# A two-layer transformer block on 8 cores: input order, one-hot by transpose, choice of scale rows inside the convolution, one weight row prepared in attention, layer 2 reordered

**Trace summary.** How to read it: one execution, slowest core, us unless ns; L and a number is a source line. 1 busy time by engine, 2 the same in 40 slices (tenths; PEclk the granted TensorE clock), 3 DMA queues, 4 the chain that set the end, 5 groups by cost and what they waited for, 6 DMA issues and landing times.

```text
span 192.6 us, 3192 instructions; the slowest of 8 cores (190.5 to 192.7 us)
## 1 busy us (share of the span) xinstructions
PE 167.1 (87%) x1255; PEld 125.5 (65%) x1258; DVE 113.4 (59%) x211; ACT 61.4 (32%) x167; POOL 66.2 (34%) x64
## 2 busy tenths in 40 slices
PE   0089999999989999779999991499999999999993
PEld 0037688787865666449779580388777777978740
DVE  3535689736784853337916244699775978252512
ACT  2054030535673446220014153665202335020000
POOL 0564000000262588355608488640012374030300
PEclk9999999999999999999999999579999999999999
DMA  4999999999959005523712299490000000000002
GB/s 60 257 377 320 305 297 326 286 312 309 261 190 340 0 0 160 146 69 89 155 61 83 83 218 266 91 240 5 3 3 0 0 0 3 3 2 3 0 0 109
DMA packets 10531, 26.18 MB, mean 136 GB/s; under 512 B 1634, under 2 KB 5090, under 8 KB 9748
## 3 DMA queue, kind: packets, MB, share of 16 engines
q1 hardware_dynamic: 8928, 18.79, 33.9%
q0 software_dynamic: 1296, 6.85, 11.5%
q10 hardware_dynamic: 292, 0.33, 0.6%
HBM read 23.87 MB, written 2.10 MB: 135 GB/s over the span
## 4 chain that ended last, share of the span: by engine, by line
PE 79%; ACT 6%; POOL 4%; DMA 4%; DVE 3%; issue 2%; SPq 1%; DVEq 0%; ACTq 0%
PE ps L1303 17%; PE ps L1312 10%; PE ps L691 10%; PE ps L1240 8%; DMA tab<-gu_table 4%; PE ps L1248 4%; PE ps L757 4%; PE ps L1259 3%; PE ps L772 2%; PE ps L1276 2%; PE ps L795 2%; PE ps L675 2%; PE ps L807 2%; POOL vb L997 2%; PE ps L736 2%
## 5 line engine op out<-in xcount | busy, mean ns | idle before, releaser
L1303 PE MATMUL ps<-xT,gu 128*128 128x256 f32 x176 | 41.8, 395 | 7.0 <-DVE h L1176 7.0
L1303 PEld LDWEIGHTS ps<-xT,gu 128*128 128x128 f32 x176 | 35.0, 200 | 16.0 <-DVE h L1176 7.4
L351 POOL TENSOR_TENSOR prob<-prob,rsum 128x512 f32<-128x512 f32 x8 | 8.3, 1041 | 42.8 <-DVE rsum L595 42.5
L1312 PE MATMUL ps<-d,h 128*128 128x512 f32 x44 | 20.6, 601 | 0.0
L691 PE MATMUL ps<-xT,w_conv 128*128 128x256 f32 x72 | 18.7, 425 | 0.2 <-ACT xT L429 0.2
L691 PEld LDWEIGHTS ps<-xT,w_conv 128*128 128x128 f32 x72 | 15.3, 216 | 3.4 <-issue 0.5
L1171 DVE SCALAR_TENSOR_TENSOR gs<-th,ps 128x256 f32<-128x256 f32 x11 | 4.6, 419 | 20.4 <-ACT th L1056 20.2
L1240 PE MATMUL ps<-xT,w 128*128 128x128 f32 x128 | 14.8, 276 | 0.6 <-ACT xT L1060 0.6
L1240 PEld LDWEIGHTS ps<-xT,w 128*128 128x128 f32 x128 | 14.4, 192 | 1.0 <-issue 0.6
L406 ACT ACTIVATE prob<-ps,nmx 128x128 f32<-128x128 f32 x32 | 11.3, 365 | 11.3 <-DVE nmx L589 10.6
L270 DVE SCALAR_TENSOR_TENSOR gu<-pk,gu 128x1408 f32<-128x1408 uint8 x8 | 12.6, 1621 | 2.7 <-ACT gu L382 2.6
(11 more groups left out here) (144 smaller groups left out, 307.6 us busy)
## 6 DMA issues: line engine op xcount, KB each, us to landing
w<-w_in SPq DMA_DIRECT2D x3, 1024.0 KB, 10.2
w_rest<-w_rest_in SPq DMA_DIRECT2D x5, 512.0 KB, 20.4
w_conv<-w_conv_in SPq DMA_DIRECT2D x4, 576.0 KB, 8.9
qk_dram<-qk SPq DMA_DIRECT2D x8, 192.0 KB, 3.3
qb<-qk_dram SPq DMA_DIRECT2D x6, 256.0 KB, 5.5
kb<-qk_dram SPq DMA_DIRECT2D x6, 256.0 KB, 5.6
pk<-gu_packed_in SPq DMA_DIRECT2D x4, 352.0 KB, 12.6
w_rest<-w_rest_in SPq DMA_DIRECT2D x1, 1024.0 KB, 20.6
```

The costliest lines, as they stand in the source:

```text
L351: pool.tensor_tensor(pv, pv, spread(rsum[:, s % 3, :], P), ALU.mult).then_inc(prob_ready, 1)
L1303: last = pe.matmul(ps[:, MM + m % 2, up * L:(up + 1) * L], gu_tile(m, k, up), xT[:, k, :], start=(k == 0), stop=(k == KD - 1))
L1312: last = pe.matmul(ps[:, ACC + t, :], h[:, n % NH, t * P:(t + 1) * P], d[:, n, 0:D], start=(n == 0), stop=(n == FT - 1), skip_group_check= ...
```

**Timings so far.**

- time, median of 3 runs: 203.71 us (203.29 to 204.98)
- profiled execution, its own time: 194.5 us
- its span, slowest core: 192.7 us (the eight: 190.5 to 192.7)
- PE busy: 167.1 us (87%)
- DVE busy: 113.4 us (59%)
- POOL busy: 66.2 us (34%)
- ACT busy: 61.4 us (32%)
- PE's share of the chain that ended last: 79%
- mean granted TensorE clock: 0.982

**Reference program.**

```python
x = L0_attn_inputs                       # (4, 512, 512)
xn = layernorm(x)
x = x + attn0(xn) + ffn0(xn)
xn = layernorm(x)
x = x + attn1(xn) + ffn1(xn)

# attn0: convolution over 3 tokens, 512 -> 384 (q, k, v of 128); 16 heads of 64,
#        causal attention in blocks of 128 tokens, wo, then proj_w to 512
# ffn0:  xn @ W_base.T + top-2 of 8 LoRA experts of rank 16
# attn1: 32 heads of 16; the softmax runs over the 32 heads of the same token
# ffn1:  4-bit weights, dequantised by group:
#   w_gu = scales_gu[g_idx_gu] * (nibble - (zeros_gu[g_idx_gu] + 1))     # 512 x 2752
#   h = silu(x @ w_gu[:, :1376]) * (x @ w_gu[:, 1376:])
#   out = h @ w_d                        # w_d dequantised in the same way, 1376 x 512
```

**Change tried.** x's first tile is the first load of the sync queue and its third tile stands before the convolution's weights; its second tile is the second load on ScalarE's queue, behind the small index block, and the iota block and the table follow it there. The one-hot matrix is no longer made from a host-built array of index rows: VectorE compares the iota with the indices into a matrix that GpSimd has zeroed, TensorE transposes it and ScalarE copies it. All three groups of choosing matmuls stand inside the convolution, after its steps 1, 3 and 5. GpSimd starts the second gather after the reciprocal roots. The rest of the preparation of k-row 2 of `gu` moves into steps 2, 4 and 6 of the attention loop. In layer 2 GpSimd clears `vb` ahead of the low parts of q and k instead of between them, both `v_rest` come before both `v_last`; the second `value_rows` follows all eight `rest`; the tanh and gating of tiles 0 and 1 move forward, and some placing steps move back.

```diff
@@ -87,7 +87,7 @@
 GU_ROW = GU_COLS + GU_COLS // NPACK
 D_ROW = D + D // NPACK
 N_INDEX = KD + FT
-C_SHIFT, C_LOW, C_ONES, C_GROUP, C_WRAPPED, N_CONTROL = N_INDEX, N_INDEX + 1, N_INDEX + 2, N_INDEX + 3, N_INDEX + 4, N_INDEX + 5
+C_SHIFT, C_LOW, C_ONES, N_CONTROL = N_INDEX, N_INDEX + 1, N_INDEX + 2, N_INDEX + 3
 
 
 B_CONV, B_Q, B_K, B_V, B_O, B_Q1, B_K1 = 0, 3, 11, 19, 27, 28, 32
...
@@ -149,7 +149,7 @@
 
 
 def layer0(nc, ctx, at, ps, x, w_conv_in, w_rest_in, bias_f, proj_b, base_b, ident, ident_bf, causal, iota8,
-           w1_in, gu_packed_in, gu_table, gu_zeros, index_rows, d_packed_in, d_table, index_in, keep):
+           w1_in, gu_packed_in, gu_table, gu_zeros, d_packed_in, d_table, index_in, keep):
     x1, idf, w_conv, xin, w1, gu, idx, w1_loaded, w, dpk, sh, bf = (keep[n] for n in "x1 idf w_conv xin w1 gu idx w1_loaded w_rest dpk sh bf".split())
     def sem(name):
         return ctx.enter_context(nc.semaphore(name))
...
@@ -162,8 +162,8 @@
         ("har", [P, NT, AR], F32), ("hT", [P, L], F32), ("brow", [P, D], F32)))
     o, brow2, neg = at.row(at.stage + KEYS_AT + 6 * GU_COLS, (("o", [P, NPAIR, L], F32), ("brow2", [P, D], F32), ("neg", [P, HG * P], BF16)))
     tab, = at.row(at.stage + 4 * (KD * LC + 3 * L + 2 * NPAIR * L), (("tab", [P, GU_COLS // 2], F32),))
-    ir, near, same, chosen = at.row(at.stage + 4 * (KD * LC + 3 * L + 2 * NPAIR * L + 3 * HG * P + 2 * HG * P + NPAIR * L), (
-        ("ir", [P, P], I32), ("near", [P, P], F32), ("same", [P, P], F32), ("chosen", [P, P], F32)))
+    near, chosen = at.row(at.stage + 4 * (KD * LC + 3 * L + 2 * NPAIR * L + 3 * HG * P + 2 * HG * P + NPAIR * L), (
+        ("near", [P, KD, P // KD], F32), ("chosen", [P, P], F32)))
     idb = sb("idb", [P, P], BF16)
     io8 = sb("io8", [P, NT * NE])
     gf = sb("gf", [P, N_INDEX])
...
@@ -198,7 +198,7 @@
     x_in = [sem(f"x_in{t}") for t in range(NTC)]
     res_in, packed_in = sem("res_in"), [sem(f"packed_in{k}") for k in range(KD)]
     gu_in = [sem(f"gu_in{k}") for k in range(KD)]
-    rows_in, tab_in, choice_chain, group_full, group_out = (sem(n) for n in "rows_in tab_in choice_chain group_full group_out".split())
+    iota_in, tab_in, choice_chain, group_full, group_out = (sem(n) for n in "iota_in tab_in choice_chain group_full group_out".split())
     zeroed, kh_zeroed, mhalf_set, brow_ready = sem("zeroed"), sem("kh_zeroed"), sem("mhalf_set"), sem("brow_ready")
     index_chain, index_ready, gu_nib, gu_z_turned, gu_z_split, gu_sum = (
         sem(n) for n in "index_chain index_ready gu_nib gu_z_turned gu_z_split gu_sum".split())
...
@@ -215,7 +215,7 @@
     hT_full, hT_ready, a_ready = sem("hT_full"), sem("hT_ready"), sem("a_ready")
     res_ready, base_full, x1_ready, st1_done = sem("res_ready"), keep["base_full"], sem("x1_ready"), keep["st1_done"]
 
-    N_CONST = 4
+    N_CONST = 3
 
     S_ROUTER = (0, 1, 2, 3, 4, 5)
     R_STEPS = 13
...
@@ -225,8 +225,7 @@
 
     SELECTED = 2
     GROUPS = ((0, 512), (512, 1024), (1024, GU_COLS // 2))
-    CHOICE = ((XT, XT + 1, XT + 2, XT + 3), (MM, MM + 1, BASE, BASE + 1), (XT, XT + 1, XT + 2, XT + 3))
-    GROUP_AFTER = 2
+    GROUP_AFTER = (1, 3, 5)
     S_GATHER = {1: 3}
     S_RESIDUAL = 4
     S_ADAPTERS = 7
...
@@ -283,20 +282,18 @@
         def packed(k):
             sp.dma_start(pk[:, k, :], gu_packed_in[:, k * GU_COLS // 4:(k + 1) * GU_COLS // 4]).then_inc(packed_in[k], 16)
 
-        sp.dma_start(sh[:], index_in).then_inc(index_loaded, 16)
         sp.dma_start(xin[0:P, 0, :], x[0:P, :]).then_inc(x_in[0], 16)
-        for r in range(KD):
-            sp.dma_start(tab[P // KD * r:P // KD * r + G_GU, :], gu_table[:, r % 2 * GU_COLS // 2:(r % 2 + 1) * GU_COLS // 2]).then_inc(tab_in, 16)
         sp.dma_start(idf[:], ident).then_inc(ident_in, 16)
-        sp.dma_start(w_conv[:, 0:CONV_LOAD], w_conv_in[:, 0:CONV_LOAD]).then_inc(conv_in[0], 16)
-        for n in range(1, N_CONV_LOADS):
+        t = NTC - 1
+        sp.dma_start(xin[0:tile_rows(t), t, :], x[t * P:t * P + tile_rows(t), :]).then_inc(x_in[t], 16)
+        for n in range(N_CONV_LOADS):
             c = slice(n * CONV_LOAD, (n + 1) * CONV_LOAD)
             sp.dma_start(w_conv[:, c], w_conv_in[:, c]).then_inc(conv_in[n], 16)
-            packed(n - 1)
+            if n < KD - 1:
+                packed(n)
         sp.dma_start(bf[:], bias_f).then_inc(const_in, 16)
         sp.dma_start(idb[:], ident_bf).then_inc(const_in, 16)
         sp.dma_start(neg[:], causal).then_inc(const_in, 16)
-        sp.dma_start(io8[:], iota8).then_inc(const_in, 16)
 
         def rest(n):
             c = slice(*REST_LOADS[n])
...
@@ -332,13 +329,15 @@
 
         pool.memset(mv[:], 0.0).then_inc(zeroed, 1)
         pool.memset(mhalf[:], -0.5).then_inc(mhalf_set, 1)
-        pool.wait_ge(mhalf_set, 1)
+        pool.memset(near[:], 0.0).then_inc(mhalf_set, 1)
+        pool.wait_ge(mhalf_set, 2)
         pool.wait_ge(index_ready, 1)
-        for k in range(SELECTED):
-            gather(k)
+        gather(0)
         for n, c in enumerate((slice(0, 1), slice(1, NTC))):
             pool.wait_ge(ve_ready, n + 1)
             pool.tensor_tensor(rstd[:, c], veps[:, c], mhalf[:, c], ALU.pow).then_inc(rstd_ready, 1)
+        for k in range(1, SELECTED):
+            gather(k)
         pool.wait_ge(xn_ready, NTC)
         for half in range(2):
             pool.memset(kh[half * DH0:(half + 1) * DH0, :, 1 - half, :], 0.0).then_inc(kh_zeroed, 1)
...
@@ -379,7 +378,7 @@
             for r in range(KD):
                 c = r % 2 * GU_COLS // 2
                 act.wait_ge(group_full, KD * n + r + 1)
-                act.activation(gu[:, r // 2, c + first:c + end], ps[:, CHOICE[n][r], 0:end - first], ACT.Copy).then_inc(group_out, 1)
+                act.activation(gu[:, r // 2, c + first:c + end], ps[:, XT + r, 0:end - first], ACT.Copy).then_inc(group_out, 1)
 
         def bias(col, r=slice(0, P)):
             return bf[r, col:col + 1]
...
@@ -415,11 +414,13 @@
                 act.activation(o[:, 2 * hg + hp, c], ps[:, AV, hp * L + c.start:hp * L + c.stop], ACT.Identity,
                                bias=bias(B_V + 2 * hg + hp)).then_inc(o_ready, 1)
 
-        act.dma_start(ir[:], index_rows).then_inc(rows_in, 16)
-        for t in range(1, NTC):
-            act.dma_start(xin[0:tile_rows(t), t, :], x[t * P:t * P + tile_rows(t), :]).then_inc(x_in[t], 16)
-        for n in range(2):
-            spread_out(n)
+        act.dma_start(sh[:], index_in).then_inc(index_loaded, 16)
+        act.dma_start(xin[0:P, 1, :], x[P:2 * P, :]).then_inc(x_in[1], 16)
+        act.dma_start(io8[:], iota8).then_inc(iota_in, 16)
+        for r in range(KD):
+            act.dma_start(tab[P // KD * r:P // KD * r + G_GU, :], gu_table[:, r % 2 * GU_COLS // 2:(r % 2 + 1) * GU_COLS // 2]).then_inc(tab_in, 16)
+        act.wait_ge(choice_chain, 2)
+        act.activation(chosen[:], ps[:, XT, 0:P], ACT.Copy).then_inc(choice_chain, 1)
         def projected(t):
             act.wait_ge(wo_done, t + 1)
             act.activation(a[:, t * P:(t + 1) * P], ps[:, mm_bank("wo"), t * P:(t + 1) * P], ACT.Identity, bias=bias(B_O)).then_inc(a_ready, 1)
...
@@ -427,7 +428,8 @@
         for k in range(0, KD, 2):
             act.wait_ge(xt_done, k + 1)
             act.activation(xT[:, k, :], ps[:, XT + k, 0:LC], ACT.Copy).then_inc(xT_act, 1)
-        spread_out(2)
+        for n in range(len(GROUPS)):
+            spread_out(n)
         act.wait_ge(const_in, 16 * N_CONST)
         for m in range(3):
             act.wait_ge(conv_full, m + 1)
...
@@ -491,16 +493,13 @@
                 dve.tensor_scalar(v, v, mv[0:tile_rows(t), t, 0:1], rstd[0:tile_rows(t), t:t + 1], ALU.subtract, ALU.mult).then_inc(xn_ready, 1)
 
         def choose():
-            group, wrapped = (sh[:, n:n + 1].bitcast(F32) for n in (C_GROUP, C_WRAPPED))
-            dve.wait_ge(index_loaded, 16)
-            dve.wait_ge(rows_in, 16)
-            dve.tensor_copy(near[:], ir[:]).then_inc(choice_chain, 1)
-            dve.wait_ge(choice_chain, 1)
-            dve.tensor_scalar(near[:], near[:], float(-G_GU), float(G_GU - 1), ALU.max, ALU.min).then_inc(choice_chain, 1)
-            dve.wait_ge(choice_chain, 2)
-            dve.tensor_scalar(same[:], near[:], group, None, ALU.is_equal).then_inc(choice_chain, 1)
-            dve.wait_ge(choice_chain, 3)
-            dve.scalar_tensor_tensor(chosen[:], near[:], wrapped, same[:], ALU.is_equal, ALU.add).then_inc(choice_chain, 1)
+            dve.wait_ge(iota_in, 16)
+            dve.wait_ge(index_chain, I_STEPS)
+            dve.wait_ge(mhalf_set, 2)
+            groups = io8[:].rearrange("p (t e) -> p t e", t=NT)[:, :, 0:G_GU]
+            for k in range(SELECTED):
+                e = dve.tensor_scalar(near[:, 2 * k:2 * k + 2, 0:G_GU], groups, gf[:, k:k + 1], None, ALU.is_equal)
+            e.then_inc(choice_chain, 1)
 
         def indices():
 
...
@@ -616,8 +615,8 @@
 
         keep["tile_steps"] = (tile_sum, tile_moments)
 
+        indices()
         choose()
```

(78 more changed lines are left out.)

**Effect.** Slower: a run takes 4.1% more time than it did.

The changed kernel takes 212.65 us (median of 10 runs, 211.48 to 213.71) beside 204.41 us for the kernel before on the same chip: a ratio of 1.0407, 95% interval 1.0345 to 1.047. It is slower, where 194.5 us was forecast.

The account below looks back on a forecast made before the run. TensorE was taken to bound the kernel. Layer 2 -9.5, VectorE work given back +1.0, the start -1.2 and attention +0.5 summed to -9.2 us, so 194.5 us, range 191.5 to 198.5.

Parts of the forecast that it names:

- The forecast gain of layer 2: Layer 2's gate-up tiles: the 7.0 us wait and 2.5 us of slow clock both go, 9.5 us saved.
- the wait for the first gated tile: Layer 2, between gate-up tiles 1 and 2: TensorE's 7.0 us wait goes, tile 0 being gated before tile 1 ends.
- the slow clock behind it: Layer 2, the two tiles after that wait: the slow clock's extra 2.5 us goes too.
- the VectorE work that had filled the wait: Layer 2: this work now runs beside busy tiles and may give back 1 us.
- taking the memsets out of the chain of low parts: Layer 2, GpSimd's q, k and v parts: without memsets between, tile 0 is gated earlier; part of the 9.5 us.
- The start: Convolution begins near 13 us, 3.9 us earlier; two choosing groups inside cost 1.15 us each; net gain 1.2 us.
- Attention: Layer 1's attention loop: TensorE's base products cover most of k-row 2's scalings and splits, at a cost of 0.5 us.
- The way to a slower end: VectorE in attention and ScalarE's copies delay TensorE, first gated tile still late: 206 us; slower by over 1% given 0.03.

Follow-up runs that it names:

- the second set of runs: The changed kernel run again as it is, beside the kernel before: 213.07 us against 205.04.

**Why the prediction was wrong.**

The change was forecast to make the kernel 9.2 us faster, and it made it 8.2 us slower. The forecast gain of layer 2 did not come, and two losses came in its place, of 3.9 to 5.9 us and of some 4 us. "Undisturbed cores" are those with a granted clock above 0.93; on them the kernel before took 191.7 us and the changed one 200.8.

The main cause of the slower kernel: GpSimd's eight memsets of `vb` were put in one block, the block runs from 95.8 to 103.1 us on core 2, and the VectorE operation that unpacks the down weight starts inside it. It takes 7.34 us instead of 1.00. VectorE's copy of layer 2's turned input stands behind it, and TensorE waits 4.0 us for that copy. The block alone, put into the kernel before, made it 3.9 us slower (199.06 against 195.15 us, ratio 1.0205, 1.0177 to 1.0234), with the same operation at 7.34 us; taken out of the changed kernel, it brought the mean span of undisturbed cores from 200.8 down to 195.9 us. In the changed kernel with k-row 2 prepared ahead of attention again, the same step took the time from 204.93 down to 199.07 us on one chip. The Trainium skill, page "SBUF — State Buffer", section "Who interferes with whom", states that a `tensor_scalar` on VectorE in a 2-port mode and a GpSimd instruction use one port pair and that the later one blocks fully. The trace agrees in kind, though it does not name the mode that the operation ran in; in extent it shows more, since VectorE was kept out not for one memset but until the last of eight had ended.

The second cause lies in layer 1's attention, which takes 4.3 us longer. With the memsets between the low parts again and k-row 2 prepared ahead of attention again, the kernel was still 3.9 us slower than before (199.07 against 195.15 us), and attention still took 4.3 us longer.

The steps of the prediction, in its order:

- That the wait for the first gated tile (7.0 us) would go was right: it is in no trace with the new order. That 9.5 us would be saved by it was wrong, and it is the step that cost the sum most. The prediction followed the gated tile and not the next thing that tile 3 hands over to, the scores, which need k back from DRAM. In the kernel before, the last of k's loads was issued at 124.9 us on core 2 and landed at 131.3, and the scores ran at 132.8; from that landing to the scores it was 1.1 to 1.9 us on the eight cores, so the scores could not begin more than that earlier unless k came sooner. With layer 2's new order alone, memsets left where they were, TensorE came to the scores early and waited 8.5 us, and over the ten microseconds in which it took up work again its clock was 0.58. The scores began 0.9 us earlier in the mean (130.9 against 131.8), and the end came 0.9 us later (189.5 against 188.6). The wait and the slow clock behind it moved by two tiles, from behind tile 1 to behind tile 3, and were not removed. What the VectorE work that had filled the wait would give back, taken at 1 us, cannot be told apart, as the gain that it was to lessen did not come.
- That taking the memsets out of the chain of low parts could only help was the other failure. It was asked what they held up where they stood, not what they would stand beside after the move. A row of the kernel before had the answer: the unpacking began at 95.7 us, just where GpSimd's gathers had ended. The move was not needed either, as the wait for the first gated tile went with the memsets left in place.
- The start: the convolution was forecast 3.9 us earlier and came 2.8 us earlier in the mean (13.3 against 16.1; 4.5 on core 2). After the choosing matmuls inside it (1.07 us for each group of 512 columns where 1.15 was taken) its end was 0.6 us earlier, where 1.2 was forecast: the right mechanism, half the size. The prediction did not look at the iota block, which is now third on ScalarE's queue and which VectorE waits for ahead of the norm. In the second set of runs it landed at 5.05 to 8.96 us, and on all eight cores the convolution began 6.4 us after it, though x's two full tiles had landed by 5.8 us. On the core where it landed at 8.96 us the convolution began at 15.4. That the start would be earlier if the norm came first is read from the traces; no kernel with it was run.
- Attention: 0.5 us was forecast and 4.3 measured. K-row 2's scaling came ahead of VectorE's maxima and reciprocals and took 1.62 and 1.90 us; GpSimd's residual add of the second tile began inside it and took 2.65 us, where it had taken 1.27; the multiply behind it in GpSimd's queue came late, and TensorE stood 2.3 us for it, where it had not stood before. At the end of the stage TensorE's granted clock was 0.58 for four microseconds, where it had been 1.00. The rows, VectorE, GpSimd, TensorE and the window of 84 to 88 us on core 2 of the changed kernel:

```profile
67.62 1.90 DVE L269 SCALAR_TENSOR_TENSOR gu<-pk,gu 128x1408 f32<-128x1408 uint8 x1
```
```profile
68.00 2.65 POOL L358 TENSOR_TENSOR x<-x,brow 128x512 f32<-128x512 f32 x1
...
73.07 1.06 POOL L350 TENSOR_TENSOR prob<-prob,rsum 128x512 f32<-128x512 f32 x1
```
```profile
74.19 0.66 PE L791 MATMUL ps<-idf,prob 128*128 128x128 f32 x4 [2.27 <-POOL prob L350]
```
```profile
84.00:88.00 4.00, 3.25 (x9) 1.57 (x8) 0.87 (x2) 0.85 (x3) 0.95 (x1) 0.58 0.44 147
```

But putting k-row 2 back ahead of attention did not return those microseconds (54.0 against 54.1 us): VectorE then came late to the keys, since the scales it multiplies by are chosen later inside the convolution and its first scaling starts 2.5 us later than in the kernel before. TensorE then stood 2.7 us for the bank that VectorE clears, where it had not stood before, and its next products took 3.60 us on core 5 where they had taken 2.09. So the loss belongs to the later choice and k-row 2's work together. That the later choice is its root is read from the traces; a kernel with only the choice put back was not run. The way to a slower end that the prediction named, at 206 us, had VectorE's work in attention delay TensorE, and that came true; its other half, the first gated tile coming late, did not, and the memset block was not in it.

The sum closes on undisturbed cores: -0.6 at the convolution, +4.3 in attention, +4.6 to the copy, -0.7 to the scores, +1.2 behind them, +8.8 us; the spans there are 200.8 and 191.7 us, and the measured times 212.65 and 204.41.

**To carry to other kernels.**

Before work is moved to another time on GpSimd, read what VectorE does at the new time: a block of memsets can shut VectorE out for its whole length, and one operation behind it can hold TensorE. When a wait is to be removed, follow the chain on to the next thing that comes from elsewhere, here a way through DRAM with 1.1 to 1.9 us of slack, and count only the gain up to there. Work that can start earlier is worth little if what it feeds, here VectorE's scaling, starts later for it. Before a queue is put in a new order, ask of each load whether an engine will now wait for it ahead of work that does not need it.

**What the runs showed of the hardware.**

- Eight GpSimd memsets back to back (7.23 us together) kept a VectorE `tensor_scalar` (SBUF to SBUF, uint32) from ending until they had all ended: 7.33 or 7.34 us on each of eight cores. Where it ran ahead of the memsets it took 1.00 us.
- Where other GpSimd work stands between the memsets, VectorE was held for about one of them. In the kernel before, a `tensor_scalar` of half the size began 0.26 us ahead of a memset of 0.95 us and took 1.63 us (1.62 or 1.63 on all eight cores); the GpSimd subtraction behind that memset took 0.91 us instead of 0.67. In the changed kernel, with no memset near, the same `tensor_scalar` took 0.59 us. VectorE and GpSimd on core 2 of the kernel before, then VectorE on core 2 of the changed kernel:

```profile
115.28 1.63 DVE L1150 TENSOR_SCALAR d<-d,sh 128x704 uint32<-128x704 uint32 x1
```
```profile
115.54 0.95 POOL L997 MEMSET vb<- 128x1024 uint32 x1
116.45 0.91 POOL L967 TENSOR_TENSOR qk<-rf,qk 128x256 bf16<-128x256 f32 x1
```
```profile
121.10 0.59 DVE L1160 TENSOR_SCALAR d<-d,sh 128x704 uint32<-128x704 uint32 x1
```

- Behind waits of TensorE of 7.0 to 8.5 us its granted clock was 0.50, the lower of its two levels (1.2 and 2.4 GHz), and then 1.00 again. In the kernel before, core 2, it read 0.50 from 123.5 to 127.5 us and 1.00 from 128 to 134; in the changed kernel, core 2, 0.50 from 137 to 142 us and 1.00 from 142 to 150; with layer 2's new order alone, core 4, 0.50 from 131.5 to 138 us and 1.00 from 138.5 to 148.
